# First expert stage started beside the last scan, in other PSUM banks; input spread, product and sums reordered at three places

## What was changed

Six things. (1) The first expert stage (image 0) uses banks 4, 5, 0, 1 for its hidden blocks and 2, 3, 2, 5 for its outputs, and its first hidden block is issued ahead of the state sums of the last but one couple of pairs, with waits on the last product and the last but one scan; two `add_zeros` are gone, `down` and `hidden` are reordered, and all its four biases are ScalarE's. (2) Banks of the gated projection, of a turn and of the logits of image 1 move. (3) At the start, the second pair's input is spread ahead of the first pair's delta. (4) The last quarter of the last pair's product by C is GpSimd's. (5) The activation of the second gate (tanh, or exp in one block) is issued after a later hidden tile. (6) In the last sum, VectorE adds the third quarter of the experts of image 1, which GpSimd has only halved, in place of GpSimd's two additions.

```diff
+POOL_SUMS = 11
 def outputs_by_act(stage):
-    return 2 * stage + (stage + 1) // 2
+    return 2 * stage + (stage + 1) // 2 + min(stage, 1)
...
-def output_on_act(im, p):
-    return p % 2 == 0 or (im == 0 and p == 3)
+def output_on_act(stage, p):
+    return p % 2 == 0 or stage == 0 or (stage % IMAGES == 0 and p == 3)
...
+        def hid_bank(stage, j):
+            return bank((4, 5, 0, 1)[j % 4]) if stage == 0 else bank(1 + j % 4)
+        def y_bank(stage, p):
+            return (2, 3, 2, 5)[p] if stage == 0 else 5 + p % 2
...
 # GpSimd
+            def last_quarter():
+                i = PAIRS - 1
+                pool.wait_ge(sum_done, (i - HC_SLOTS) // 2 + 1)
+                pool.wait_ge(scan_done, PAIRS)
+                pool.tensor_tensor(hc_of(i)[:, 3], states_of(i)[:, 3], img(bc[:, DIRS - 1, 1], 1), ALU.mult).then_inc(hc_done, 1)
+            last_quarter()
...
             for q in range(3):
                 pool.wait_ge(comb, 21 + q + 1)
                 halve(1, q)
+                if q == 2:
+                    break
...
 # ScalarE
-                    if j == (5 if stage == 0 else 1):
+                    if j == (11 if stage == 0 else 5 if stage == 1 else 3):
                         second_gate(f, im)
                     if j == 7:
                         biased_output(f, im, 0)
+                    if j == 11 and stage == 0:
+                        biased_output(f, im, 1)
...
 # TensorE
             delta_known(0, 1)
+            spread_input(1)
             pe.wait_ge(first_cols_zero, 1)
             delta_known(0, 0)
             spread_delta(0)
-            spread_input(1)
...
+                    elif base == 0 and j == 0:
+                        pe.wait_ge(mul_done, products_by_dve(PAIRS - 1))
+                    elif base == 0:
+                        pe.wait_ge(scan_done, PAIRS - 1)
...
             logits_of(0, 0)
-            add_zeros()
+            pe.wait_ge(w1_scaled, 4)
+            hidden(0, 0, 0)
             sum_states(PAIRS // 2 - 2)
-            add_zeros()
-            pe.wait_ge(w1_scaled, 4)
-            pe.wait_ge(scan_done, PAIRS)
-            hidden(0, 0, 0)
+            hidden(0, 0, 1)
+            down(0, 0, 0)
             sum_states(PAIRS // 2 - 1)
-            hidden(0, 0, 1)
+            hidden(0, 0, 2)
+            pe.wait_ge(logits_read, 1)
             project_gated(1)
-            down(0, 0, 0)
-            hidden(0, 0, 2)
             down(0, 0, 1)
+            hidden(0, 0, 3)
+            pe.wait_ge(resid, norm_no(1, 1))
             output_turn(0, 0, 0)
             turn(1, 1)
-            hidden(0, 0, 3)
             down(0, 0, 2)
+            down(0, 0, 3)
             turned(1, 1)
             logits_of(0, 1)
             output_turn(0, 0, 1)
-            down(0, 0, 3)
+            pe.wait_ge(yb_act, 3)
             hidden(0, 1, 0)
...
 # VectorE
-                for s in range(2):
-                    dve.tensor_tensor(hc_of(i)[:, 2 * s:2 * s + 2], states_of(i)[:, 2 * s:2 * s + 2], last_c, ALU.mult).then_inc(hc_last, 1)
+                dve.tensor_tensor(hc_of(i)[:, 0:2], states_of(i)[:, 0:2], last_c, ALU.mult).then_inc(hc_last, 1)
+                dve.tensor_tensor(hc_of(i)[:, 2], states_of(i)[:, 2], img(bc[:, DIRS - 1, 1], 1), ALU.mult).then_inc(hc_last, 1)
...
                 link(dve.tensor_tensor(by[:, :, 0:2], by[:, :, 0:2], by[:, :, 2:4], ALU.add))
+                third = four[1][2].rearrange("p (t e c) -> p t e c", t=TPI, e=4)
+                dve.wait_ge(acc_ready, POOL_SUMS)
+                link(dve.tensor_tensor(by[:, :, 0:2], by[:, :, 0:2], third[:, :, 0:2], ALU.add))
```

More of the change, by code:

```diff
@@ L102, in outputs_by_act @@
 def outputs_by_act(stage):
-    return 2 * stage + (stage + 1) // 2
+    return 2 * stage + (stage + 1) // 2 + min(stage, 1)
 def outputs_by_dve(stage):
-    return 2 * stage - (stage + 1) // 2
-def output_on_act(im, p):
-    return p % 2 == 0 or (im == 0 and p == 3)
+    return 2 * stage - (stage + 1) // 2 - min(stage, 1)
+def output_on_act(stage, p):
+    return p % 2 == 0 or stage == 0 or (stage % IMAGES == 0 and p == 3)
 def products_by_dve(i):
@@ L152, in turn_bank @@
                 return bank(7)
+            if (n, im) == (1, 1):
+                return bank(6)
             if (n, im) in ((4, 1), (5, 0)):
@@ L159, in gated_bank @@
         def gated_bank(im):
-            return bank(0) if im else bank(7)
+            return bank(7)
         def logits_bank(f, im):
+            if (f, im) == (0, 1):
+                return bank(6)
             return bank(7) if (f, im) in ((0, 0), (2, 0), (3, 0)) else bank(0)
@@ L570, in _ @@
                     ins = pool.tensor_tensor(x_of[1], x_of[1] if q or e else x[:, n_out - 1, TPI:2 * TPI], by_expert(1, q)[:, :, e], ALU.add)
-                    if q < 2 or e == 0:
+                    if q < 1 or e == 0:
                         summed(ins)
-            ins.then_inc(y_summed, 1)
+                    else:
+                        ins.then_inc(y_summed, 1)
         @block.scalar
@@ L674, in experts @@
                         attended(1)
-                    act.activation(hid[:, j], bank(1 + j % 4)[:, 0:HALF], func, bias=b1).then_inc(hid_ready, 1)
-                    if j == (5 if stage == 0 else 1):
+                    act.activation(hid[:, j], hid_bank(stage, j)[:, 0:HALF], func, bias=b1).then_inc(hid_ready, 1)
+                    if j == (11 if stage == 0 else 5 if stage == 1 else 3):
                         second_gate(f, im)
@@ L688, in biased_output @@
                 act.wait_ge(y_ready, 4 * (IMAGES * f + im) + p + 1)
-                act.activation(yb[:, p], bank(5 + p % 2)[:, 0:HALF], ACT.Identity, bias=col(f"b2_{f}", p)).then_inc(yb_act, 1)
+                act.activation(yb[:, p], bank(y_bank(IMAGES * f + im, p))[:, 0:HALF], ACT.Identity, bias=col(f"b2_{f}", p)).then_inc(yb_act, 1)
             def second_gate(f, im):
@@ L976, in sum_states @@
                         for j in range(2):
+                            if i == PAIRS - 1 and s == 1 and j == 1:
+                                pe.wait_ge(hc_done, PAIRS)
                             g, m = four_tiles[i][j][s]
@@ L1053, in hidden @@
                         pe.wait_ge(hid_ready, base + j - 2)
+                    elif base == 0 and j == 0:
+                        pe.wait_ge(mul_done, products_by_dve(PAIRS - 1))
+                    elif base == 0:
+                        pe.wait_ge(scan_done, PAIRS - 1)
                     blk = 4 * p + (j % 4) // 2
-                    pe.matmul(bank(1 + j % 4)[:, 0:HALF], w1_block(f, blk), img(xt[0:CH], im), start=True, stop=True)\
+                    pe.matmul(hid_bank(IMAGES * f + im, j)[:, 0:HALF], w1_block(f, blk), img(xt[0:CH], im), start=True, stop=True)\
                       .then_inc(hid_ps, 1)
-                    pe.matmul(bank(2 + j % 4)[:, 0:HALF], w1_block(f, blk + 2), img(xt[CH:P], im), start=True, stop=True)\
+                    pe.matmul(hid_bank(IMAGES * f + im, j + 1)[:, 0:HALF], w1_block(f, blk + 2), img(xt[CH:P], im), start=True, stop=True)\
                       .then_inc(hid_ps, 1)
@@ L1063, in down @@
                 base = 16 * stage
-                if p >= 2:
-                    pe.wait_ge(yb_dve, outputs_by_dve(stage) + 1) if p == 3 else pe.wait_ge(yb_act, outputs_by_act(stage) + 1)
+                if p == 2:
+                    pe.wait_ge(yb_act, outputs_by_act(stage) + 1)
+                if p == 3 and stage:
+                    pe.wait_ge(yb_dve, outputs_by_dve(stage) + 1)
+                if stage == 0 and p < 2:
+                    pe.wait_ge(scan_done, PAIRS)
                 for q in range(4):
                     j = 4 * p + q
-                    pe.wait_ge(hid_ready, base + j + 1)
+                    pe.wait_ge(hid_ready, base + j + (2 if stage == 0 and p == 3 and q == 0 else 1))
                     o = CH * (q % 2)
-                    last = pe.matmul(ps[o:o + CH, 5 + p % 2, 0:HALF], w2[f][:, 4 * p + 2 * (q % 2) + q // 2], hid[:, j],
+                    last = pe.matmul(ps[o:o + CH, y_bank(stage, p), 0:HALF], w2[f][:, 4 * p + 2 * (q % 2) + q // 2], hid[:, j],
                                      start=(q < 2), stop=(q >= 2), skip_group_check=True)
@@ L1076, in output_turn @@
                 stage = IMAGES * f + im
-                if output_on_act(im, p):
+                if stage == 0:
+                    pe.wait_ge(yb_act, p + 1)
+                elif output_on_act(stage, p):
                     pe.wait_ge(yb_act, outputs_by_act(stage) + p // 2 + p % 2 + 1)
@@ L1683, in biased_output @@
                 dve.wait_ge(y_ready, 4 * (IMAGES * f + im) + p + 1)
-                dve.tensor_scalar(yb[:, p], bank(6)[:, 0:HALF], col(f"b2_{f}", p), None, ALU.add).then_inc(yb_dve, 1)
+                dve.tensor_scalar(yb[:, p], bank(y_bank(IMAGES * f + im, p))[:, 0:HALF], col(f"b2_{f}", p), None, ALU.add).then_inc(yb_dve, 1)
             added = [None] * TPI
@@ L1771, in outputs_weighed @@
             def outputs_weighed(f, im):
```

(3 more changed lines are left out.)

## The program it belongs to

```python
# mixer 0, for each of 4 directions k; 128 inner channels, 16 states
h = exp(dt[..., None] * A) * h + (dt * ut)[..., None] * bt[:, None, :]
y_t = einsum('bdn,bn->bd', h, ct)
...
y = ys.sum(0) * silu(z)
x = x + y @ out_proj_w                       # then layer norm
# experts 0: 8 experts, top 2 of the router's logits
g = softmax(top2(ln(x) @ Wr + br))
x = x + sum_e g_e * (gelu(ln(x) @ W1[e] + b1[e]) @ W2[e] + b2[e])
...
# experts 3: 16 experts, top 2; a gated hidden layer, then the weighted sum over experts
```

## Baseline

| | |
|---|---|
| time, median of 3 (lowest to highest) | 281.8 us (281.43 to 282.04) |
| profiled execution: time; span in its trace | 281.84 us; 280.1 us |
| granted TensorE clock | 1.0 (full, 2.4 GHz) |
| busy: PE, DVE, ACT, POOL | 261.5, 222.8, 157.2, 128.8 us |
| chain that ended last | PE 47%, DVE 30%, issue 11%, ACT 5%, POOL 4% |

### Its profile

How to read it: one execution, slowest core, us unless ns; L and a number is a source line. 1 busy time by engine, 2 the same in 40 slices (tenths; PEclk the granted TensorE clock), 3 DMA queues, 4 the chain that set the end, 5 groups by cost and what they waited for, 6 DMA issues and landing times.

```text
span 280.1 us, 5082 instructions
## 1 busy us (share of the span) xinstructions
PE 261.5 (93%) x1804; PEld 137.4 (49%) x1817; DVE 222.8 (80%) x591; ACT 157.2 (56%) x355; POOL 128.8 (46%) x93
## 2 busy tenths in 40 slices
PE   7999999899999999899999899899999899999993
PEld 2442322232222465455556587655557554665661
DVE  3516999999999998998785987746778448899774
ACT  1337656456545654573776589775741658644450
POOL 4401799999999998644100255400010000000175
PEclk9999999999999999999999999999999999999999
DMA  5996000000000000000500000000000000000000
GB/s 150 297 384 239 2 0 0 4 0 1 0 4 0 0 2 0 2 0 7 221 0 2 1 4 0 2 2 0 1 4 0 2 0 1 2 0 2 1 0 19
DMA packets 5290, 9.50 MB, mean 34 GB/s; under 512 B 2721, under 2 KB 3425, under 8 KB 5010
## 3 DMA queue, kind: packets, MB, share of 16 engines
q1 hardware_dynamic: 5266, 9.19, 9.7%
HBM read 9.06 MB, written 0.13 MB: 33 GB/s over the span
## 4 chain that ended last, share of the span: by engine, by line
PE 47%; DVE 30%; issue 11%; ACT 5%; POOL 4%; DMA 1%; POOLq 0%; DVEq 0%; ACTq 0%
DVE arena L1589 12%; PE ps L1070 6%; PE ps L1055 6%; DVE arena L1552 4%; PE ps L985 3%; PE ps L829 3%; PE ps L1355 3%; PE ps L913 2%; PE ps L793 2%; PE ps L1310 2%; PE ps L1088 2%; PE ps L973 2%; ACT arena L675 2%; PE ps L907 2%; PE ps L1318 2%
## 5 line engine op out<-in xcount | busy, mean ns | idle before, releaser
L509 POOL TENSOR_TENSOR arena<-arena 128x1024 f32<-128x1024 f32 x31 | 72.4, 2356 | 11.7 <-DVE arena L1589 11.6
L1589 DVE TENSOR_TENSOR_SCAN arena<-ps,arena 128x1024 f32<-128x1024 f32 x32 | 72.5, 2280 | 0.6 <-ACT ps L631 0.5
L462 POOL TENSOR_TENSOR rstd<-ve,mhalf 128x2 f32<-128x2 f32 x14 | 9.9, 705 | 93.1 <-DVE ve L1467 85.6
L637 ACT ACTIVATE ps<-ps,aneg 128x510 f32<-128x510 f32 x48 | 29.7, 657 | 14.5 <-PE ps L913 14.4
L1552 DVE TENSOR_TENSOR arena<-ps,arena 128x1024 f32<-128x1024 f32 x26 | 31.2, 1202 | 0.7 <-PE ps L927 0.5
L675 ACT ACTIVATE arena<-ps,cols 128x256 f32<-128x256 f32 x64 | 25.6, 474 | 9.3 <-PE ps L1057 6.3
L913 PE MATMUL ps<-arena 32*128 32x510 f32 x96 | 27.5, 635 | 1.9 <-DVE arena L1552 1.2
L985 PE MATMUL ps<-idle 128*128 128x512 bf16 x97 | 26.5, 381 | 1.6 <-issue 1.4
L927 PE MATMUL ps<-arena 32*128 32x512 f32 x76 | 21.2, 634 | 0.0
L1055 PE MATMUL ps<-xt,arena 64*128 64x256 f32 x64 | 19.0, 407 | 1.6 <-ACT arena L675 1.5
L985 PEld LDWEIGHTS ps<-idle 128*128 128x128 bf16 x108 | 8.1, 99 | 23.5 <-issue 18.6
(11 more groups left out here) (213 smaller groups left out, 573.5 us busy)
## 6 DMA issues: line engine op xcount, KB each, us to landing
arena<-in_w SPq DMA_DIRECT2D x5, 512.0 KB, 5.7
bias<-in_rpb SPq DMA_DIRECT2D x1, 1408.0 KB, 8.5
w<-in_w SPq DMA_DIRECT2D x2, 512.0 KB, 6.2
arena<-in_w SPq DMA_DIRECT2D x1, 1024.0 KB, 11.4
arena<-in_w_conv SPq DMA_DIRECT2D x1, 576.0 KB, 3.8
w_bc<-in_w_bc SPq DMA_DIRECT2D x1, 512.0 KB, 6.1
c<-in_c SPq DMA_DIRECT2D x1, 336.0 KB, 5.3
arena<-in_spread SPq DMA_DIRECT2D x1, 256.0 KB, 6.3
```

The lines of the kernel that those rows point to most:

```text
L509: pool.tensor_tensor(hc_of(i), states_of(i), token_row(i, 1), ALU.mult).then_inc(hc_done, 1)
L637: act.activation(a, a, ACT.Exp, scale=aneg[:, q:q + 1]).then_inc(exp_done, 1)
L1589: dve.tensor_tensor_scan(h, decay_banks(i).rearrange("p s l -> p (s l)"), h, 0.0, ALU.mult, ALU.add).then_inc(scan_done, 1)
```

## A guess before measuring

After the last scan, TensorE (busy 12.61 of 12.90 us) was taken to bound the chain, VectorE's scans before it. Gains of 2.2 + 0.3 + 0.4 + 0.2 = 3.1 us, less 0.3, gave 279.0 us, range 277.8 to 280.6.

## On the chip

Faster: a run takes 0.6% less time than it did.

| | before | changed |
|---|---|---|
| time, median (lowest to highest) | 281.78 us (281.43 to 282.04) | 280.2 us (280.06 to 280.21) |
| ratio, 95% interval | | 0.994 (0.9926 to 0.9954) |
| span of the profiled execution | 280.1 us | 278.3 us |

The change is 1.6 us faster. One further execution of the changed kernel, the first that was profiled, took 1,353 us with all of TensorE's matmuls slow; it is left out. The trace used here is of a later execution of 280.2 us; the median of the four measured with it is 280.11 us, ratio 0.9943 (0.9926 to 0.996).

What follows compares the result with a forecast made beforehand.

Steps and rivals of the forecast that it cites:

- the work behind the last scan: First expert stage: zero matmuls (0.59 us) and first hidden block (about 1.0 us) leave TensorE's path after the last scan.
- the product: Last pair's product by C: a quarter on GpSimd and a down product ahead cut the state sums by 0.6 us.
- the start: Kernel start: spreading the second pair's input first starts the first product about 0.4 us earlier, passing through to 128.3 us.
- The second gate's activation: Second expert stage: issuing the tanh later removes perhaps 0.3 us of TensorE waiting on ScalarE.
- The end: Last sum: GpSimd's two additions (1.05 us) go, VectorE adds a wider one (0.4 to 0.5 us); about 0.2 us gained.
- The bias: First expert stage: moving the second bias to ScalarE is not on the path, so no gain was counted.
- new waits: Allowance of 0.3 us taken off the gain, because down products now share banks with each other.
- The rival that did not come: Between logits and last sums TensorE idles, its clock halves for about six microseconds of work: 283 us; chance of slower 0.04.

## Review

### Why the prediction was right in direction and too large

The time is 280.2 us where 281.8 was; 279.0 was forecast, with 277.8 to 280.6. The range held, and the gain is 1.6 us and not 2.8. Three of its terms (the work behind the last scan, the product, the start) were wrong in mechanism, and gains that it did not foresee (an earlier turn, the gates of later blocks) came in their place; that the time still lies in the range is partly luck.

**Main cause of the measured gain.** Two parts carry it. The new order and banks of the first expert stage, with its second bias on ScalarE, are worth 0.7 us: with all of the change but this the kernel took 280.84 us (by the traces it is 0.89 us behind the second stage, of which 0.31 us is lost again in the second block). The second gate's activation behind a later hidden tile is worth 0.5 us: with it moved back the kernel took 280.65 us, and the third block's expert stage went from 13.75 us back to 14.29. Giving GpSimd a quarter of the last product takes 0.35 us away: with it undone the kernel took 279.76 us. By the traces, start and end give 0.08 and 0.12 us.

**The step that failed: TensorE's work behind the last scan.** The prediction took 12.61 busy us of 12.90, from 128.3 us on, for the sign that each microsecond of TensorE behind the last scan counts, and put 1.6 us on the zero matmuls and the first hidden block that leave this place. VectorE's gating product, which starts when the last sums have ended, gained nothing from it: it starts at 131.53 us in the changed kernel and at 131.51 us with the old order put back. The sums start at 129.72 and at 129.45 us and end together, since VectorE's last product, which they read, ends at 130.33 and 130.31 us: behind the scan it is this product that sets their end, and not the TensorE work ahead of them. What the new order gave came behind it: the turn of image 1's norm has one `down` product less ahead of it and starts 0.80 us earlier (135.57 against 136.37 us), which brought VectorE forward by 0.53 us, and the bias off VectorE gave 0.39 us more. TensorE itself gained more, and reaches the second stage's first hidden block 2.15 us earlier than in the kernel before; but VectorE's first weighted sum moved up by 1.14 us, and at the next turn TensorE waits 1.33 us for VectorE's norm. With 1.25 us of idle matmuls put into that wait the kernel took 280.23 us against 280.1 (at most 0.3 us more, if each is set against the kernel before measured beside it), so TensorE had most or all of that to spare. A busy share of 98% did not mean that TensorE alone set the time: VectorE's chain was nearly as long, and bound as soon as TensorE had less to do.

**The term with the wrong sign: a quarter of the last product on GpSimd.** Forecast 0.6 us off, measured 0.35 us on. VectorE needed 2.49 us for three quarters where it had needed 2.21 for four. Both inputs of both engines lie in SBUF, and a quarter took VectorE 945 ns beside GpSimd, where two quarters took 679 ns without it: it ended 0.28 us behind GpSimd's quarter, as if it had waited for it. The row of 2.21 us held the two halves as one; taken apart (1,607 and 679 ns) it would have shown this before the change.

**The start.** Forecast 0.4 us, measured 0.08. The prediction took the second pair's input as queued behind the first pair's delta, so that spreading it first would save most of the product's wait of 0.46 us. The two spreads start 0.01 us apart in both kernels, on other rows of the array, so their order hardly matters, and the wait is still 0.38 us. The Trainium skill (TensorEngine Tiling (Array Packing), "Key Properties") says that different tiles of the array can run matmuls in parallel; the trace agrees with these 0.01 us.

**The second gate's activation.** Its later place was forecast to give 0.3 us in the second stage; there it gave nothing, since VectorE sets that stage's end. By the traces it gave 0.25 us in the second block and 0.55 in the third, which the prediction did not look at; by the times both together are 0.5 us.

**The end.** GpSimd's last two additions for one more on VectorE was forecast to give 0.2 us; by the traces it gave 0.12, and VectorE's added sum took 0.42 us. It was not run alone.

**The bias.** The prediction held that the engine of the first stage's second bias is not on the path, and the time bears it out: with it on VectorE the kernel took 280.14 us. But that is luck. Where it stands it costs VectorE 0.36 us; with it on ScalarE, VectorE waits 0.31 us longer near 195 us, in the second block. The four kernels with the bias on ScalarE all show this wait and the three with it on VectorE do not; its cause is open. The 0.3 us that the prediction took off for new waits, of `down` products that share banks, is of that size by chance.

**The rival that did not come.** The prediction feared that without the zero matmuls TensorE idles and its clock falls to half, for a time of 283 us. The granted clock is 1.00 (2.4 GHz) from 118 to 131 us, and TensorE is busy for 6.89 of the last 7.00 us of that stretch, with the hidden blocks and the `down` product in the place of the zeros. No run here shows matmuls at half clock, so neither the six microseconds of slow work nor the 283 us could be checked.

**What the parts do not explain.** They add up to 1.05 us, and 1.6 was measured (1.5 if the changed kernel's 280.11 us is set against 281.62 us, the median of 13 executions of the kernel before, which spread from 281.33 to 282.17). In the trace before, the copy of B at 23.5 us is 0.39 us later than in the changed kernel's trace, in load and first matmuls that the change does not touch; the other kernels run here lay 0.14 to 0.48 us ahead of it. About 0.2 us of that is the profiled execution itself, which took 281.84 us. The remaining 0.2 us may be in the measured gain without coming from the change; this, and the rest of the difference, is not explained. The parts measured by undoing them suffer little from it: at that copy their traces lie within 0.09 us of the changed kernel's, except that with the bias on VectorE (0.25 us).

### What to carry to other kernels

When work is taken off a busy engine, follow the next engine's chain to the place where the two meet: the gain is the smaller of the two leads there (here 1.19 us where TensorE had been 2.15 us ahead), and a wait that appears (1.33 us) is room for other work. What counts is what stands ahead of the instruction that the other engine waits for: one `down` product less ahead of a turn gave 0.53 us, and a reordering ahead of sums that wait for VectorE's product gave nothing. Before work is moved from VectorE to GpSimd, look at the same instruction with and without GpSimd beside it; where both read SBUF, the helper can cost more than it takes off (here 0.35 us). An activation that waits for another engine, ahead of tiles that are ready, is cheap to move, in every stage; it gave 0.5 us in stages that it held up and nothing in one that VectorE held.

### What the runs showed of the hardware

A VectorE product of 128 x 512 with both inputs in SBUF took 679 ns alone and 1,607 to 1,620 ns when it started beside a GpSimd product that ran on for some 1.1 us. A VectorE addition of 128 x 256 in the last sum of the changed kernel took 0.66 us where it overlapped GpSimd's addition of that size, and the next one, without it, 0.42 us. That GpSimd addition took 0.72 us, and one like it 0.73 us at 272.27 us with VectorE idle, so there only VectorE was slowed. GpSimd's own quarter of the product, 128 x 256 too, took 1.18 us, and ended 0.59 us behind VectorE's instruction that it overlapped. In all these rows the later of the two ends behind the earlier by about what is left to do alone: VectorE 0.55 us for 128 x 512 and 0.28 to 0.29 us for 128 x 256, GpSimd 0.59 us (an estimate from its 2.35 us for 128 x 1024). They look like two engines that take turns at SBUF, not like two that each run at a lower rate; no run separates the two directly.

At the end of the program the granted clock was not full in the changed kernel. The stretches are those of the changed kernel and of the kernel before, busy us by engine, clock third from the end; the changed kernel is 1.8 us further on in it:

```profile
272.00:278.00 6.00, 1.62 (x12) 0.84 (x8) 3.11 (x8) 0.60 (x1) 2.61 (x5) 0.96 0.05 11
```

```profile
272.00:278.00 6.00, 3.30 (x26) 1.75 (x20) 4.10 (x8) 1.27 (x3) 5.09 (x10) 1.00 0.05 11
```

TensorE's last matmul ended at 273.7 us there, and the clock was 1.00 up to 277 us and 0.79 from 277 to 278 us, so no matmul ran at the lower clock.
